# Attention kernel: heads of two groups loaded during the projections, and the first pass as one list with 53 pieces ahead of the loop

**Profile.** How to read it: one execution, slowest core, us unless ns; L and a number is a source line. 1 busy time by engine, 2 the same in 40 slices (tenths; PEclk the granted TensorE clock), 3 DMA queues, 4 the chain that set the end, 5 groups by cost and what they waited for, 6 DMA issues and landing times. The chain is left out here.

```text
span 1773.6 us, 26053 instructions
## 1 busy us (share of the span) xinstructions
PE 1317.7 (74%) x7183; PEld 714.7 (40%) x7239; DVE 1268.8 (72%) x2564; ACT 874.5 (49%) x1615; POOL 955.4 (54%) x1018
## 2 busy tenths in 40 slices
PE   5847777778778678999252799998998898703628
PEld 2313333333333267999231244443343343303524
DVE  6999999999996542153753978889889886361315
ACT  5756666566665624565132056655565566502310
POOL 1579999999994027334652021213463454774750
PEclk9869999999999969999676799999999999956969
DMA  1000000000005236778214130100120113032325
GB/s 53 0 1 0 1 0 1 1 0 1 0 1 208 119 101 178 210 217 223 77 48 138 77 127 37 51 37 29 54 73 37 40 41 99 10 55 62 97 75 193
DMA packets 112247, 122.76 MB, mean 69 GB/s; under 512 B 28274, under 2 KB 87903, under 8 KB 108312
## 3 DMA queue, kind: packets, MB, share of 16 engines
q1 hardware_dynamic: 90616, 99.87, 18.3%
q0 software_dynamic: 10240, 15.79, 3.0%
q10 hardware_dynamic: 11264, 5.60, 1.1%
HBM read 76.68 MB, written 50.52 MB: 72 GB/s over the span
## 5 line engine op out<-in xcount | busy, mean ns | idle before, releaser
L1870 ACT ACTIVATE t_PT<-t_ps_s 128x1024 f32<-128x1024 f32 (+3 forms) x384 | 294.7, 811 | 241.9 <-PE t_ps_s L2183 241.1
L1895 DVE TENSOR_REDUCE t_negm<-t_ps 128x1 f32<-128x512 f32 (+4 forms) x624 | 368.7, 640 | 54.4 <-PE t_ps L2167 25.9
L440 POOL TENSOR_TENSOR s_HC<-s_H,X 128x512 f32<-128x512 f32 x256 | 321.6, 1290 | 25.1 <-DVE s_H L564 18.8
L602 PE MATMUL ps_y<-s_HC,ident 128*128 128x512 f32 x512 | 252.6, 617 | 0.3
L2164 PE MATMUL t_ps<-heads 128*128 128x512 bf16 (+3 forms) x720 | 218.4, 340 | 43.6 <-DVE t_negm L1895 24.1
L1802 POOL TENSOR_SCALAR_AFFINE_SELECT t_PT<-t_PT 128x512 f32<-128x512 f32 x128 | 84.1, 659 | 305.7 <-ACT t_PT L1870 305.2
L2183 PE MATMUL t_ps_s<-heads 128*128 128x512 bf16 (+3 forms) x760 | 180.0, 329 | 9.2 <-DMA heads<-max_parts 4.4
L2198 PE MATMUL t_ps_c<-t_PT,t_VG 128*32 128x512 f32 (+3 forms) x1536 | 163.9, 500 | 1.1 <-ACT t_CT L1832 0.6
L2164 PEld LDWEIGHTS t_ps<-heads 128*128 128x128 bf16 x768 | 74.0, 100 | 206.7 <-DVE t_negm L1895 146.9
L504 ACT ACTIVATE s_dA<-m_DT,s_A 128x512 f32 (+1 forms) x192 | 127.5, 712 | 60.3 <-DVE s_H L564 60.1
L1786 POOL DMA_INDIRECT slots<-X,t_idx_s x128 | 127.2, 994 | 34.8 <-issue 34.8
(11 more groups left out here) (329 smaller groups left out, 2588.1 us busy)
## 6 DMA issues: line engine op xcount, KB each, us to landing
f_w<-in_W_dram SPq DMA_DIRECT2D x93, 256.0 KB, 5.0
heads<-qk_parts SPq DMA_DIRECT2D x96, 192.0 KB
token_expert_rows<-k_zero SPq DMA_DIRECT2D x8, 1024.0 KB, 11.0
y_Y<-token_expert_rows SPq DMA_DIRECT2D x8, 1024.0 KB, 12.9
qk_parts<-p_parts SPq DMA_DIRECT2D x48, 128.0 KB, 2.4
f_XS<-expert_rows SPq DMA_DIRECT2D x19, 256.0 KB, 4.4
expert_rows_out<-f_YB ACTq DMA_DIRECT2D x19, 256.0 KB
slots<-X SPq DMA_DIRECT2D x8, 560.0 KB, 5.4
```

The lines of the kernel that those rows point to most:

```text
L440: nc.gpsimd.tensor_tensor(HC[:, g % RING, c, :], H[:, g % RING, c, :], C_sb[:, g % RING, :], ALU.mult).then_inc(s_hc, 1)
L602: nc.tensor.matmul(ps_y[c][:], ident[:], HC[:, g % RING, c, :], start=g == 0, stop=g == N - 1, skip_group_check=True).then_inc(s_y, 1)
L1870: nc.scalar.activation(PT[:, n % RP, 2 * p:2 * p + 2, 0:wd], src, ACT.Exp, scale=DK ** -0.5).then_inc(s_exp, 1)
L1895: nc.vector.tensor_reduce(out, ps_1[use % BANKS1][:, 0:h * width].rearrange("p (h k) -> p h k", h=h), AX.X, ALU.max, negate=True).then_inc ...
```

**Starting point.**

| | us |
|---|---|
| median of 3 runs (1772.98 to 1775.04) | 1773.33 |
| the profiled execution, its own time | 1775.64 |
| its span | 1773.6 |
| projections, first to last instruction | 903.9 to 968.7 |
| first pass ahead of the loop, first piece | 971.5 |
| first scores of group 0, the loop's start | 1022.3 |
| last scores of group 15 | 1534.5 |

**Reference program.**

```python
q = jnp.einsum('bsd,hdk->bhsk', x, Wq) + bq[None, :, None, :]
k = jnp.einsum('bsd,hdk->bhsk', x, Wk) + bk[None, :, None, :]
v = jnp.einsum('bsd,hdk->bhsk', x, Wv) + bv[None, :, None, :]
scores = jnp.einsum('bhqk,bhsk->bhqs', q, k) / jnp.sqrt(jnp.float32(dk))
scores = jnp.where(causal_mask, jnp.float32(-1000000000.0), scores)
weights = jax.nn.softmax(scores, axis=-1)
ctx = jnp.einsum('bhqs,bhsk->bhqk', weights, v)
x = _layernorm(x + concat(ctx) @ Wo + bo)
```

**Change tried.** The projections' weights lie in the tile `over`, allocated earlier, and SP loads them at the end of the first mixture of experts. The parts have four buffers (RQ) in place of two. The heads of groups 0 and 1 are loaded from ACT's queue, after chunks 3 and 5; SP issues the maxima of group 0 before the heads of groups 2 and 3. The first pass is one running list: 53 pieces ahead of the loop (39 of group 0, 14 of group 1) in place of 78, and 39 per group after that, so that group 14 carries the last 25. `MAX_AT` is slot 33 for the transpose of the maxima. In the DVE program, the routing work beside is drained at the end of group 14 and not right behind the last rank. The diff, without the renamed buffer indices of ACT and DVE:

```diff
@@ -844,6 +844,12 @@
 def turns(q, ring):
 
     return q // ring + 1
+
+
+def projection_weights(keep):
+
+    flat = keep["over"][:].rearrange("p t e -> p (t e)")
+    return [flat[:, j * P:(j + 1) * P] for j in range(3)], flat[:, 3 * P:3 * P + 2], flat[:, 4 * P:5 * P]
 
 
 def ffn(nc, io, keep):
@@ -974,6 +980,13 @@
                     weights(k)
                 if q + 2 < NQ:
                     rows_in(q + 2)
+            w, bias, v_b = projection_weights(keep)
+            for dst, src in (
+                [(w[j], io[n]) for j, n in enumerate(("Wq", "Wk", "Wv"))]
+                + [(bias[:, j:j + 1], io[n].rearrange("h (k a) -> (h k) a", a=1)) for j, n in enumerate(("bq", "bk"))]
+                + [(v_b, io["bv"].rearrange("(a h) k -> a (h k)", a=1).broadcast_to([P, P]))]
+            ):
+                sp.dma_start(dst, src).then_inc(keep["s_pw"], 16)
 
         @block.gpsimd
         def _(pool):
@@ -1396,6 +1409,10 @@
 SLOTS = E1 * CAP
 
 
+RQ = 4
+HEADS_AT = (3, 5)
+
+
 def load_heads(sp, dram, keep, b, g, zeros):
 
     Q, K, s_ld = keep["Q"][g], keep["K"][g], keep["s_ld"][g]
@@ -1415,50 +1432,34 @@
         sb = lambda n, s, d=F32: ctx.enter_context(nc.sbuf_tensor("p_" + n, s, d))
         sem = lambda n: ctx.enter_context(nc.semaphore("p_" + n))
         bank = lambda n: ctx.enter_context(nc.psum_tensor("p_" + n, [P, CH], F32))
-        w = [sb(f"w{j}", [P, P]) for j in range(3)]
-        bias = sb("bias", [P, 2])
-        v_b = sb("v_b", [P, P])
+        w, bias, v_b = projection_weights(keep)
         stage = sb("stage", [P, 2, CH])
         zero = sb("zero", [P, 2 * CH], BF16)
-        parts = sb("parts", [P, 2, 2, PARTS, CH], BF16)
+        parts = sb("parts", [P, RQ, 2, PARTS, CH], BF16)
         rest = sb("rest", [P, 2, 2, CH])
         ps = [[bank(f"ps{k}{x}") for x in range(2)] for k in range(2)]
         ps_v = [bank(f"ps_v{k}") for k in range(2)]
-        s_w, s_z, s_zd, s_ps, s_p0, s_r, s_p1, s_p2 = (sem(n) for n in ("weights", "zeroed", "zeros_stored", "qk_psum", "part0", "rest", "part1", "part2"))
+        s_w = keep["s_pw"]
+        s_z, s_zd, s_ps, s_p0, s_r, s_p1, s_p2 = (sem(n) for n in ("zeroed", "zeros_stored", "qk_psum", "part0", "rest", "part1", "part2"))
         s_st, s_v, s_vt, s_q = sem("staged"), sem("v_psum"), sem("v"), sem("head_buffers")
-        s_d = [sem(f"stored{k}") for k in range(2)]
+        s_d = [sem(f"stored{k}") for k in range(RQ)]
 
         ctx.enter_context(nc.allow_non_contiguous_dma(reason="small per-feature vectors"))
         block = ctx.enter_context(nc.Block())
 
         @block.sync
         def _(sp):
-            for dst, src in (
-                [(w[j][:], io[n]) for j, n in enumerate(("Wq", "Wk", "Wv"))]
-                + [(bias[:, j:j + 1], io[n].rearrange("h (k a) -> (h k) a", a=1)) for j, n in enumerate(("bq", "bk"))]
-                + [(v_b[:], io["bv"].rearrange("(a h) k -> a (h k)", a=1).broadcast_to([P, P]))]
-            ):
-                sp.dma_start(dst, src).then_inc(s_w, 16)
             sp.wait_ge(s_z, 1)
             sp.dma_start(dram["zeros"].rearrange("r (a n) -> (r a) n", a=GH), zero[0:PARTS * GH, :]).then_inc(s_zd, 16)
 
-            def store(i, k):
+            for i in range(NCH):
                 for x in range(2):
                     sp.wait_ge(s_p2, i * 2 + x + 1)
                     for a in range(PARTS):
-                        rows = dram["qk"][x, a, i // 2, :, :, k * CH:(k + 1) * CH].rearrange("d h t -> h d t")
-                        sp.dma_start(rows, parts[:, k, x, a, :]).then_inc(s_d[k], 16)
-            store(0, 0)
-            store(1, 1)
-            sp.wait_ge(s_zd, 16)
-            for k in range(2):
-                sp.wait_ge(s_d[k], 16 * 2 * PARTS)
-            sp.wait_ge(s_q, 2)
-            load_heads(sp, dram, keep, 0, 0, dram["zeros"])
-            for i in range(2, NCH):
-                store(i, i % 2)
-            for k in range(2):
-                sp.wait_ge(s_d[k], 16 * 2 * PARTS * NCH // 2)
+                        rows = dram["qk"][x, a, i // 2, :, :, i % 2 * CH:(i % 2 + 1) * CH].rearrange("d h t -> h d t")
+                        sp.dma_start(rows, parts[:, i % RQ, x, a, :]).then_inc(s_d[i % RQ], 16)
+            for k in range(RQ):
+                sp.wait_ge(s_d[k], 16 * 2 * PARTS * NCH // RQ)
 
         @block.gpsimd
         def _(pool):
@@ -1480,15 +1481,26 @@
             act.wait_ge(s_w, 16 * 6)
 
             def split(i, k):
-                if past(i):
-                    act.wait_ge(s_d[k], (i - k) * 16 * PARTS)
+                if i >= RQ:
+                    act.wait_ge(s_d[i % RQ], i // RQ * 16 * 2 * PARTS)
                 for x in range(2):
                     act.wait_ge(s_ps, i * 2 + x + 1)
-                    nc.scalar.activation(parts[:, k, x, 0, :], ps[k][x][:], ACT.Identity, bias=bias[:, x:x + 1]).then_inc(s_p0, 1)
+                    nc.scalar.activation(parts[:, i % RQ, x, 0, :], ps[k][x][:], ACT.Identity, bias=bias[:, x:x + 1]).then_inc(s_p0, 1)
                 for x in range(2):
                     act.wait_ge(s_r, i * 2 + x + 1)
-                    nc.scalar.activation(parts[:, k, x, 1, :], rest[:, k, x, :], ACT.Copy).then_inc(s_p1, 1)
-            twos(act, NCH, split)
+                    nc.scalar.activation(parts[:, i % RQ, x, 1, :], rest[:, k, x, :], ACT.Copy).then_inc(s_p1, 1)
+
+            def heads(g):
+
+                for k in range(2):
+                    act.wait_ge(s_d[k], 16 * 2 * PARTS)
+                act.wait_ge(s_zd, 16)
+                act.wait_ge(s_q, 2 * g + 2)
+                load_heads(act, dram, keep, 0, g, dram["zeros"])
+            for i in range(NCH):
+                split(i, i % 2)
+                if i in HEADS_AT:
+                    heads(HEADS_AT.index(i))
 
         @block.vector
         def _(dve):
...
@@ -1549,6 +1562,12 @@
            ("places", 0, 2, 6), ("places", 1, 2, 7), ("places", 2, 2, 7), ("places", 3, 2, 8)]
 
 
+
+
+FIRST = NI + 3 * NI // 8
+MAX_AT = -(-4 * NB * (2 * NI - FIRST) // NI) + 2
+
+
 def ring(gi):
 
 
@@ -1559,9 +1578,9 @@
     for n in range(NB):
         for x in range(4):
             at = 4 * n + x
-            if gi + 2 < TG:
-                uses += [("item", i, n, x) for i in range(NI * at // (4 * NB), NI * (at + 1) // (4 * NB))]
-            if at == 3 and gi + 1 < TG:
+            begin = FIRST + NI * gi
+            uses += [("item", i, n, x) for i in range(begin + NI * at // (4 * NB), begin + NI * (at + 1) // (4 * NB)) if i < TG * NI]
+            if at == MAX_AT and gi + 1 < TG:
                 uses.append(("max", 0, n, x))
             if x == 2 and n == LAG + 1 and gi:
                 uses.append(("context", 1, n, x))
@@ -1573,7 +1592,7 @@
 
 
 USES = [ring(gi) for gi in range(TG + 1)]
-BEGIN = [2 * NI + 1]
+BEGIN = [FIRST + 1]
 for _uses in USES:
     BEGIN.append(BEGIN[-1] + len(_uses))
 
@@ -1704,9 +1723,9 @@
                 sp.wait_ge(s_ms[g], b * 16 * PARTS + 16 * PARTS)
                 sp.dma_start(Q[g][MROW:MROW + PARTS].rearrange("r j t -> r (j t)"), dram["max"][g]).then_inc(s_ml[g], 16)
 
-            for g in range(1, NG):
+            maxima(0)
+            for g in range(len(HEADS_AT), NG):
                 load_heads(sp, dram, keep, 0, g, dram["zeros"])
-            maxima(0)
             sp.wait_ge(s_m, 8)
             for q in range(8):
                 rows = slots[q * (SLOTS // 8):(q + 1) * (SLOTS // 8), :].rearrange("(p a) n -> p (a n)", p=P)
@@ -2083,7 +2102,7 @@
             also(nc.vector.memset(base[:, 0, :], 0.0))
             also(nc.vector.tensor_copy(XM[:, :, DST:DST + TOPK], dest_i))
             dve.wait_ge(s_rt, m)
-            for n in range(NI):
+            for n in range(FIRST - NI):
                 first_pass(1, n, NI + 1 + n)
 
             beside = iter(())
@@ -2100,7 +2119,7 @@
                         for _ in beside:
                             pass
                     if kind == "item":
-                        first_pass(gi + 2, i, use)
+                        first_pass(i // NI, i % NI, use)
                     elif kind == "max":
                         parts(gi + 1, use)
                     elif kind == "context":
@@ -2119,10 +2138,7 @@
                         beside = place(q, 0, QTR)
                     if k % 2:
                         next(beside, None)
-                    if gi + 2 == TG and kind == "rank" and i:
-                        for _ in beside:
-                            pass
-                if gi + 3 == TG:
+                if gi + 3 == TG or gi + 2 == TG:
                     for _ in beside:
                         pass
             q = BATCH - 1
@@ -2267,7 +2283,7 @@
                             if when != [n, x]:
                                 continue
                             if kind == "item":
-                                item(gi + 2, i, use)
+                                item(i // NI, i % NI, use)
                             elif kind == "max":
```

(16 more changed lines are left out.)

**After the run.** Run time stayed within half a per cent, up by 0.32%.

The changed kernel took 1781.26 us (median of 17 runs, 1778.06 to 1787.46), the kernel before 1776.89 us beside it (17 runs): ratio 1.0032, interval 1.0021 to 1.0043. It is 4.4 us slower, where 20 us less were forecast. The profiled executions have spans of 1781.6 and 1773.6 us (after, before).

A forecast was written before the change was run, and what follows sets the result against it. ACT's queue was taken to bound the projections and DVE the prologue. Savings of 15, 14 and 3 us, less 6 for moved pieces and 6 for stalls, made 20 us less: 1753 us, range 1742 to 1764.

The forecast's parts named there:

- earlier maxima: Prologue: group 0's maxima, loaded before the later heads, are there before the first scores, which waited to 1022.3; 3 us less.
- Later the queue should be empty: Loop, maxima moved to slot 33 of 48: 8 us from transpose to landing, against 8 to 9 us left in the group.
- The rival of the forecast: Loop: maxima's round trip stays 12.7 us, PE stands about 5 us before each of 15 groups; 1822 us, slower given 0.05.
- The projections: 15 us forecast: Projections: early weights take off 5 us, four buffers of parts remove 18 us of store waits, less 8 for head loads.
- The waits named: ACT in the projections: 8.13 us waiting for PE, which waits for weights, and 18.02 us for stores behind head loads.
- the 8 us for the head loads: Projections: cost estimated for ACT issuing 14 head loads itself and the stores competing with them.
- The prologue: 17 us forecast: Prologue, set by DVE: 25 of group 1's 39 pieces leave, 14.1 us less; earlier maxima of group 0, 3 us less.
- Group 14: 5 to 7 us forecast: Group 14: the 25 moved pieces are not saved and give back 5 to 7 us there.
- Other stalls: 6 us forecast: Loop: 6 us counted for stalls in 15 groups, 3 of them before the last group.

**Why the prediction was wrong.**

The kernel became 4.4 us slower (1776.89 to 1781.26, ratio 1.0032) where 20 us less were forecast. The loads of heads move at only 78 GB/s and hold up whatever small or urgent transfer stands behind them, at two places: the maxima of group 1 at the loop's start, for which PE stood 14.50 us, and the stores that end the projections. The forecast gave ACT 5 us for earlier weights, about 10 us net for stores that no longer make it wait, 14 us for 25 pieces out of the prologue and 3 us for earlier maxima; it took off 6 us for the same pieces in group 14 and 6 us for short stalls.

- **"Later the queue should be empty" when a group's maxima go out to DRAM and back: false for group 1, and the main cause.** The maxima of group 1 are stored at 1025.79, behind 2.4 MB of heads of groups 2 and 3 issued since 996.3 and 8 writes of zeros of 560 KB. An estimate from the traces: at 78 GB/s the heads are 31 us, and a sixteenth of the zeros (0.29 MB at 26 GB/s an engine) 11 us, so the queue is empty at about 1038; the load that brings the maxima back was issued at 1041.71. PE stood 14.50 us, and the lead over the kernel before, read at ACT's context copies, fell from 23.1 to 6.4 us in that one group. With the old list and slot 3, and all else as changed, these maxima needed the same 15.92 us from store to load and PE waited 0.5 us: the slack of nearly a whole group hid the queue, and slot 33 took the slack away. With the zeroing alone moved behind these maxima the kernel took 1771.9 us, with the heads of group 3 alone moved 1771.9 us: each shortens the queue and wins 9.3 to 9.4 us. For the later groups the step was right: the trip takes between 2.3 and 4.3 us. The rival of the forecast, that the trip stays at 12.7 us and stops PE about 5 us before each of 15 groups, did not come; one stop of 14.5 us did.
- **The projections: 15 us forecast, 4.5 us came.** The waits named were the right ones and nearly went (8.13 to 1.50 us, 18.02 to 5.87 us). Mis-sized was the 8 us for the head loads: two groups of them now share the stage with the stores, and the last stores set its end, not ACT. ACT finished at 948.1, the stage ended at 965.9. With only the heads of group 1 taken out again the 48 stores took 38.8 us in place of 52.2, the stage 46.1 us in place of 60.6 and the kernel 1767.9 us, 13.3 us less. That the loads went through ACT's queue did not keep them out of SP's way. The Trainium skill says so in "DMA: Bandwidth & Descriptors", section "Rules for kernel authors": spreading DMAs over issuing engines "doesn't help" bandwidth, since all use the same 16 DMA engines. The traces agree with these two durations.
- **The prologue: 17 us forecast, 19.2 us came.** 14 pieces in place of 39 and the maxima of group 0 ahead of the heads (2.3 us from store to load, in place of 23.5).
- **Group 14: 5 to 7 us forecast, 6.3 us came** (31.8 to 38.1 us between ACT's context copies of groups 13 and 14).
- **Other stalls: 6 us forecast, 5.8 us came, which is luck.** The forecast meant PE waiting for maxima, and apart from the one stop PE waited 1.3 us for them in the whole loop, before the last group. The 5.8 us are 1.8 us before the last group and 4.0 us over 12 groups. For the 4.0 the trace offers a place (PE's loads wait 9.2 us in 11 pieces for DVE's copy of the transposed maxima, and 0.4 us before), but no run tested it.

The queue at the loop's start was put there by the change itself. To bring group 0's maxima sooner (3 us of the forecast), SP waits for them before it issues the heads of groups 2 and 3. It issues nothing from 967.2 to 993.7, and most of that time the DMA engines are idle, as the last two numbers of this window show (their share and GB/s):

```profile
972.00:990.00 18.00, 14.86 (x57) 4.73 (x58) 18.00 (x33) 0.00 (x0) 0.24 (x1) 0.80 0.00 1
```

In the kernel before, head loads moved at 80 GB/s there (975 to 990). In the kernel whose heads of group 1 were taken out of the projections they were loaded in this gap, and group 0's maxima still needed only 2.3 us. Loading heads of group 2 or 3 in it was not tried.

The terms close: 20 us less, with 10.5 us too much credited to the projections and 16.7 us for the stall, less 2.2 us more in the prologue, make 5 us more; measured 4.4. With both queues shortened (group 1's heads loaded by SP at the attention's start, the zeroing issued behind group 1's maxima) and the list of 53 pieces kept, the kernel took 1755.5 us, near the 1753 forecast. That too is in part two errors that offset each other: with the heads of group 1 out the projections shorten by 19.0 us where 15 were forecast, and the loop stays 17.9 us longer than before (530.1 us) where 12 were.

What the two parts are worth is also shown. The old list of 78 pieces with everything else changed took 1765.5 us, and its loop 511.8 us, as long as before (512.2); so the list, with its late maxima, makes the kernel 15.8 us slower, and most of what it loses in the loop is the stall in the first group's queue. With both queues short, the list of 53 took 1755.5 us; 78 pieces with only the projections' queue short took 1754.3, and needed no more, since its PE waited 0.5 us for maxima. The 1.2 us between them are within their intervals: the pieces that leave a prologue bound by DVE come back in the loop (14.7 us won, 18.3 us lost in the two profiles).

**What to carry to other kernels.**

Work moved later takes slack from the transfer that depends on it: before moving a producer, take from the trace the time from store to load of that transfer and what stands in the queues at its new time, for the first rounds by themselves, where setup transfers still run. A wait for a DMA that goes away on one engine is worth what the last transfer of the stage allows; add the bytes of a stage over the rate at which they really move. A few bytes needed soon go ahead of bulk loads that are needed late.

**What the runs showed of the hardware.**

Head loads (24 rows of 8 KB each, 192 KB) move at 78 GB/s with a share of 0.19 of the 16 DMA engines, which is what three busy engines give, 26 GB/s each; stores from 128 partitions reach 233 to 237 GB/s at 0.80 to 0.81. The outermost dimension of these loads is the three parts or the three copies. The Trainium skill states this rule ("DMA: Bandwidth & Descriptors", section "Rules for kernel authors"): an outermost dimension below 16, such as a broadcast of c copies, confines a DMA to at most c engines. The share of 0.19 agrees; a load laid out for 16 engines was not tried. Not expected was how much this holds up transfers that reach 233 GB/s by themselves: 48 stores took 52.2 us beside two groups of heads and 38.8 us beside one, with the traffic at 78 GB/s in one stretch of 5 us where stores were waiting. SP itself is held up: it needed 17.3 us to issue 8 writes behind two groups of heads, 9.2 us behind one and 8.1 us when nothing stood there.

In the stall PE did nothing, and the granted clock of TensorE fell to 0.50, its lower level (1.2 GHz; 1035 to 1040). The first four score matmuls after it took 1.89 us; at a granted clock of 1.00 (2.4 GHz; 1074 to 1079) the first four of a group took 1.03 us, so a stall costs somewhat more than its length.
